# Routing weights sent along with the gathered rows, routed rows added by indexed transfers, and the maxima turned one place earlier

### What is the reference?

```python
# layer 0, experts
tkw = scores at the 8 chosen experts; tkw = tkw / (tkw.sum(-1) + 1e-20) * 2.5
combine = (one_hot(tki, 32) * tkw[..., None]).sum(1)
g = silu(einsum('th,eih->tei', h, w_gate)); u = einsum('th,eih->tei', h, w_up)
routed = einsum('tei,ehi->th', g * u * combine[:, :, None], w_down)
x = x + tanh(g_ffn[0]) * (routed + shared)
# layer 1, attention (8 batches of 256 rows in the kernel)
scores = where(abs(i - j) <= 64, q @ k.T / 4, -inf)
x = x + tanh(g_xattn[1]) * (softmax(scores) @ v @ Wo.T + bo)
```

### Which lines change?

The weights, times tanh and 2.5, are stored behind each row of `h_rows` (32 numbers more a row, 1152 bytes in place of 1024), and come with the gathered rows. In each step VectorE picks the column of the tile's expert (`tile_weights`) and scales the result on eviction; `slot_weight` is gone. Tiles 0 and 1 are still fetched to `Z` and added by VectorE, now without weights. For tiles 2 to 15 the indexed transfers add to `X` themselves; each waits until the one before it for the same tile has landed, and tiles go in rounds of two (2, 3) and four (4 to 7, 8 to 11, 12 to 15), the first eight of four in front of attention. In attention TensorE turns the maxima of the next batch in front of `values(4)`, not behind it and the query projection. VectorE's loop over the expert steps is written out, with the constants behind step 7 of it. Left out of the diff below are names of rooms, the turning of each tile's expert number to all partitions, and counts of semaphores.

```diff
@@ -372,7 +377,13 @@
         GATED, RANKED, LISTED = 1, 2, 3
         SECOND, OFFS, HOT = 1, 2, NT + 3
         BIASES, LIST_OUT = HOT + 1, HOT + 2
-        G_BASE, IN_BASE, ROWS_BASE = 32 * BODIES, 64 * B, 64
+        G_BASE, ROWS_BASE = 32 * BODIES, 64
+
+        def landed(t):
+
+            return 64 + 128 * (t // 4 - (0 if t % 4 >= 2 else 1))
+
+        IN_BASE = [landed(NT - 4 + n) + 128 for n in range(4)]
 
 
         GATES_AFTER, FIRST_UNITS = (3, 5), (5, 7)
...
@@ -467,14 +478,18 @@
             def store_rows(q):
 
                 sp.wait_ge(rows_lo_done, 2 * q + 2)
-                sp.dma_start(h_rows[4 * P * q:4 * P * q + 4 * P, :].rearrange("(c p) n -> p c n", c=4),
-                             H16[:, 4 * q:4 * q + 4, :]).then_inc(h_stored, 16)
+                sp.dma_start(h_rows[4 * P * q:4 * P * q + 4 * P, 0:D].rearrange("(c p) n -> p c n", c=4),
+                             H16[:, 4 * q:4 * q + 4, :].bitcast(I32)).then_inc(h_stored, 16)
 
             for m in range(RAWS, NE):
                 sp.wait_ge(raw_split[m % RAWS], m // RAWS)
                 sp.dma_start(raw[m % RAWS], wexp[m, :, :]).then_inc(raw_loaded[m % RAWS], 16)
                 if m in (6, 8, 10, 12):
                     store_rows((m - 6) // 2)
+                if m == 22:
+                    sp.wait_ge(weights_ready, 1)
+                    sp.dma_start(h_rows[:, D:HROW // 2].rearrange("(c p) n -> p c n", c=NT),
+                                 w8.bitcast(I32).rearrange("p (c n) -> p c n", c=NT)).then_inc(w_stored, 16)
 
             def load_piece(n, split):
 
...
@@ -645,33 +663,47 @@
             pool.wait_ge(h_stored, 64)
             pool.wait_ge(gate_up_done, UNITS)
             pool.wait_ge(logits_done, 1)
+            pool.wait_ge(w_stored, 16)
             for s in range(TPAIRS):
+                if s == 3:
+                    pool.wait_ge(raw_split[3], (NE - 4) // RAWS + 1)
+                    pool.wait_ge(raw_split[4], (NE - 5) // RAWS + 1)
                 if s >= BODY:
                     pool.wait_ge(g_turned, s - BODY + 1)
+                    pool.wait_ge(w_taken, s - BODY + 1)
                 for j in range(2):
                     a = 2 * s + j
                     nc.gpsimd.indirect_dma_start(
-                        out=G[:, s % BODY, 2 * D * j:2 * D * j + 2 * D], out_offset=None, in_=h_rows,
+                        out=G[s % BODY][:, HROW * j:HROW * j + HROW].bitcast(I32), out_offset=None, in_=h_rows,
                         in_offset=bass.IndirectOffsetOnAxis(ap=token_of[:, a:a + 1], axis=0))\
                         .then_inc(g_loaded[s % BODY], 16)
                 if s == TPAIRS // 2:
                     head_selector()
 
-            def fetch(b, g):
-
-                if b:
-                    pool.wait_ge(z_added, 16 * (b - 1) + 4 * g + 4)
-                t = 2 * b + g // 2
+            def fetch(g):
+
+                t = g // 2
                 for k in range(4 * (g % 2), 4 * (g % 2) + 4):
                     nc.gpsimd.indirect_dma_start(
-                        out=Z[:, (g // 2) * TOP_K + k, :], out_offset=None, in_=y_rows,
+                        out=Z[:, t * TOP_K + k, :], out_offset=None, in_=y_rows,
                         in_offset=bass.IndirectOffsetOnAxis(ap=slot_of[:, t * TOP_K + k:t * TOP_K + k + 1], axis=0))\
                         .then_inc(z_moved[g], 16)
+
+            def add_fetched(tiles, first, last):
+
+                for k in range(first, last):
+                    for t in tiles:
+                        pool.wait_ge(z_moved[t % 4], landed(t) + 16 * k)
+                        nc.gpsimd.indirect_dma_start(
+                            out=X[:, t, :], out_offset=None, in_=y_rows,
+                            in_offset=bass.IndirectOffsetOnAxis(ap=slot_of[:, t * TOP_K + k:t * TOP_K + k + 1], axis=0),
+                            compute_op=ALU.add).then_inc(z_moved[t % 4], 16)
 
             for q in range(BODY):
                 pool.wait_ge(y_stored[q], 16 * BODIES)
             for g in range(4):
-                fetch(0, g)
+                fetch(g)
+            pool.wait_ge(added, NC)
 
             def keys_lo(b):
                 pool.wait_ge(kh_done, b + 1)
...
@@ -697,12 +729,13 @@
                                         H2[:, n, :, 0:D], ALU.subtract).then_inc(r2_lo_done, 1)
 
             def attend(b, par):
-                if b + 3 < B:
-                    fetch(b + 3, 0)
-                    fetch(b + 3, 1)
+                fours = range(8 + 4 * (b // 2), 12 + 4 * (b // 2))
+                half = 4 * (b % 2)
+                if b < 4:
+                    add_fetched(fours, half, half + 2)
                 add_bias(b)
-                if b + 3 < B:
-                    fetch(b + 3, 2)
+                if b < 4:
+                    add_fetched(fours, half + 2, half + 3)
                 if b + 2 < B:
                     inverse_root(7 + b, 2 * b + 4, 2 * b + 6)
                     keys_lo(b + 2)
...
@@ -712,24 +745,22 @@
                     inverse_root(6 + B, FIRST_TILES, FFN_EARLY)
                 if b + 1 < B:
                     values_lo(b + 1, 1 - par)
-                if b + 3 < B:
-                    fetch(b + 3, 3)
+                if b < 4:
+                    add_fetched(fours, half + 3, half + 4)
                 if b >= B - 2:
                     for n in range(3):
                         rows2_lo(3 * (b - B + 2) + n)
 
-            fetch(1, 0)
+            add_fetched((2, 3), 0, 2)
             inverse_root(5, 0, 2)
-            for g in range(1, 4):
-                fetch(1, g)
+            add_fetched((2, 3), 2, TOP_K)
             keys_lo(0)
             values_lo(0, 0)
-            fetch(2, 0)
-            fetch(2, 1)
+            add_fetched(range(4, 8), 0, 3)
             inverse_root(6, 2, 4)
-            fetch(2, 2)
-            fetch(2, 3)
+            add_fetched(range(4, 8), 3, 6)
             keys_lo(1)
+            add_fetched(range(4, 8), 6, TOP_K)
             for b in range(B):
                 attend(b, b % 2)
 
...
@@ -1360,6 +1391,9 @@
                 step.wait()
                 step.inc(nc.vector.tensor_scalar(tB[:, :], tB[:, :], tgw[:, 2:3], SCALE, ALU.mult, ALU.mult))
                 step.wait()
+                w_of = w8.rearrange("p (t e) -> p t e", e=E)
+                nc.vector.tensor_tensor(w_of, w_of, tB[:, :].unsqueeze(2).broadcast_to([P, NT, E]), ALU.mult)\
+                    .then_inc(weights_ready, 1)
 
             def slot_numbers():
 
...
@@ -1418,20 +1454,10 @@
                                             ALU.is_equal).then_inc(one_a_ready, 1)
                 dve.wait_ge(erow_turned, 1)
                 nc.vector.tensor_copy(offs[:, EPAD:EPAD + TILES], ps[0:1, 3, 0:TILES]).then_inc(offs_ready, 1)
+                step.inc(nc.vector.tensor_copy(tile_e[:, :], ps[:, 3, 0:TILES]))
+                step.wait()
                 dve.wait_ge(ones_used, NT)
                 nc.vector.tensor_copy(token_of, ps[:, 1, 0:TILES]).then_inc(list_ready, 1)
-
-            def slot_weight(k):
-
-                by_tile = slots.rearrange("p (t e) -> p t e", e=E)
-                of_tile = sc.rearrange("p (t e) -> p t e", e=E)
-                step.inc(nc.vector.tensor_tensor(of_tile, by_tile, tops[:, :, k:k + 1].broadcast_to([P, NT, E]),
-                                                 ALU.is_equal))
-                step.wait()
-                step.inc(nc.vector.tensor_tensor(sc, sc, w8, ALU.mult))
-                step.wait()
-                step.inc(nc.vector.tensor_reduce(weight_of[:, :, k], of_tile, AX.X, ALU.add))
-                step.wait()
 
             def add_shared(c):
 
...
@@ -1518,11 +1544,28 @@
                 since(dve, dn_done, s - 1)
                 nc.vector.tensor_copy(HTt[q % 2], ps16[6 + q % 2][:, 0:4 * P]).then_inc(ht_done, 1)
 
+            def tile_weights(s):
+
+                of_row = G[s % BODY].bitcast(F32).rearrange("p (j n) -> p j n", j=2)
+                since(dve, y_done, s - BODY + 1)
+                since(dve, w_taken, s - 1)
+                for j in range(2):
+                    at = 2 * (s % BODY) + j
+                    last = nc.vector.scalar_tensor_tensor(
+                        masked_w[:, (at % 4) * E:(at % 4) * E + E], expert_no[:, :], tile_e[:, 2 * s + j:2 * s + j + 1],
+                        of_row[:, j, D:D + E], ALU.is_equal, ALU.mult, accum_out=slot_w[:, at:at + 1])
+                last.then_inc(w_taken, 1)
+
             def tile_out(s, q, uses):
 
                 dve.wait_ge(dn_done, s + 1)
+                dve.wait_ge(w_taken, s + 1)
                 since(dve, y_stored[q % BODY], 16 * uses)
-                nc.vector.tensor_copy(Y[:, q % BODY, :], ps[:, 4 + q % 2, :]).then_inc(y_done, 1)
+                for j in range(2):
+                    at = 2 * (q % BODY) + j
+                    last = nc.vector.tensor_scalar(Y[:, q % BODY, j * D:j * D + D], ps[:, 4 + q % 2, j * D:j * D + D],
```

(88 more changed lines are left out.)

### Where does the old version spend its time?

The page is one execution under the profiler, slowest core; times in us unless marked ns, Lnnn a source line. Parts: engine busy times, 40 slices in busy tenths (PEclk is TensorE's granted clock), DMA queues, the critical chain, the costliest instruction groups (busy, mean ns, idle before and its releaser), DMA issues.

```text
span 1030.4 us, 22111 instructions
## 1 busy us (share of the span) xinstructions
PE 785.1 (76%) x7596; PEld 567.6 (55%) x7597; DVE 723.0 (70%) x1567; ACT 488.0 (47%) x772; POOL 509.2 (49%) x485
## 2 busy tenths in 40 slices
PE   4277287799899999513878678686876799999995
PEld 3134165677777777301555445453544457678884
DVE  6985788755555555667788786787877566757774
ACT  4577754455555555422745354453554523224332
POOL 4767517566676663468565383644112332306631
PEclk9568559999999999755899586686878699999998
DMA  7164405475555559554222021111000001112210
GB/s 267 45 207 138 138 11 155 135 248 171 167 162 173 171 156 152 194 171 140 76 68 59 26 67 42 57 50 34 2 1 32 32 1 42 63 46 82 80 52 22
DMA packets 50871, 101.34 MB, mean 98 GB/s; under 512 B 8112, under 2 KB 30640, under 8 KB 50672
## 3 DMA queue, kind: packets, MB, share of 16 engines
q0 software_dynamic: 16416, 44.85, 16.3%
q1 hardware_dynamic: 34384, 55.52, 16.2%
HBM read 70.72 MB, written 29.62 MB: 97 GB/s over the span
## 4 chain that ended last, share of the span: by engine, by line
PE 52%; DVE 26%; issue 8%; POOL 6%; ACT 4%; DMA 2%; SPq 0%; DVEq 0%; ACTq 0%; POOLq 0%
PE ps L1966 13%; PE ps L1967 12%; PE ps L1968 12%; DVE X L1662 4%; PE ps L2092 3%; POOL HT L666 3%; PE ps L2117 3%; DVE ew_raw L1638 3%; DVE nm L1598 2%; PE ps L2260 2%; DVE shift L1677 1%; PE ps L2228 1%; DVE stats L1139 1%; PE ps L2250 1%; PE ps L2074 1%
## 5 line engine op out<-in xcount | busy, mean ns | idle before, releaser
L653 POOL DMA_INDIRECT HT<-h_rows,decs x160 | 157.1, 982 | 119.6 <-PE ps L2092 58.0
L666 POOL DMA_INDIRECT HT<-y_rows,slot_of x128 | 135.6, 1059 | 121.3 <-DVE X L1662 64.9
L1503 DVE SCALAR_TENSOR_TENSOR prod<-ps,act_s 128x256 f32<-128x256 f32 x80 | 33.9, 424 | 103.1 <-ACT act_s L939 102.9
L933 ACT ACTIVATE stage<-ps 128x1024 f16<-128x1024 f16 x80 | 81.7, 1022 | 43.5 <-PE ps L2092 41.7
L1966 PE MATMUL ps<-big,stage 128*128 x320 | 87.9, 275 | 0.2 <-issue 0.2
L1967 PE MATMUL ps<-big,stage 128*128 x320 | 87.7, 274 | 0.0
L1968 PE MATMUL ps<-big,stage 128*128 x320 | 87.7, 274 | 0.0
L1044 ACT ACTIVATE TM<-ps 128x768 f32<-128x768 f32 x64 | 51.6, 807 | 69.0 <-PE ps L2260 68.4
L1966 PE MATMUL ps<-big 128*128 128x256 f16 x240 | 69.6, 290 | 11.2 <-DVE big L1270 9.7
L1966 PE MATMUL ps<-big,H_hi 128*128 (+1 forms) x272 | 74.2, 273 | 4.0 <-DVE H_lo L1796 2.5
L1598 DVE TENSOR_REDUCE nm<-ps 128x4 f32<-128x768 f32 x64 | 60.9, 951 | 22.9 <-PE ps L2233 22.6
(11 more groups left out here) (413 smaller groups left out, 2487.1 us busy)
## 6 DMA issues: line engine op xcount, KB each, us to landing
y_rows<-HT SPq DMA_DIRECT2D x80, 256.0 KB
ew_raw<-in_wexp SPq DMA_DIRECT2D x14, 384.0 KB, 3.5
qa<-in_wexp SPq DMA_DIRECT2D x13, 384.0 KB, 3.4
TM<-in_wrest SPq DMA_DIRECT2D x9, 480.0 KB, 3.9
pc_raw<-in_wexp SPq DMA_DIRECT2D x7, 384.0 KB, 3.6
HT<-h_rows,decs POOLq DMA_INDIRECT x160
ew_raw<-in_wrest SPq DMA_DIRECT2D x5, 480.0 KB, 4.0
TM<-in_ctx SPq DMA_DIRECT2D x4, 512.0 KB, 8.6
```

Source lines behind the costliest of these rows:

```text
L653: nc.gpsimd.indirect_dma_start(out=G[:, s % BODY, 2 * D * j:2 * D * j + 2 * D], out_offset=None, in_=h_rows, in_offset=bass.IndirectOffset ...
L666: nc.gpsimd.indirect_dma_start(out=Z[:, (g // 2) * TOP_K + k, :], out_offset=None, in_=y_rows, in_offset=bass.IndirectOffsetOnAxis(ap=slot ...
L933: nc.scalar.activation(gT[:, q % 2, :], ps16[q % 2], ACT.Copy).then_inc(gt_done, 1)
```

### What were the times without the change?

| what | before |
|---|---|
| time of the runs, median | 1030.86 us |
| the profiled execution's own time | 1032.15 us |
| its span, and mean granted TensorE clock | 1030.4 us, 0.847 |
| TensorE busy | 785.1 us (76%) |
| VectorE busy | 723.0 us (70%) |
| ScalarE busy | 488.0 us (47%) |
| GpSimd busy | 509.2 us (49%) |
| chain that ended last, by engine | PE 52%, DVE 26%, issue 8%, POOL 6%, ACT 4%, DMA 2% |

### What did the forecast say?

TensorE was taken to pace the expert stage, GpSimd the start of attention, VectorE and TensorE the batches after. 1031 - 5 + 16 - 26 - 7 = 1009, set to 1013 us because gains may meet other waits; range 996 to 1038.

### What happened to the run time?

Run time went up by 6.9%.

The changed kernel took 1106.07 us (median of 4 runs, 1101.57 to 1107.43) against 1032.52 us for the kernel before in the same comparison: a ratio of 1.0695, 95% interval 1.0668 to 1.0722. Predicted were 1013 us, with a range of 996 to 1038.

The account below looks back on a forecast made before the run.

Parts of the forecast that it names:

- 5 us gained were forecast: Expert stage: VectorE's slot-weight picking goes, and its idle time should hold the added weight operations and scaled eviction; 5 us gained.
- The step that failed: Expert stage: VectorE's idle time should hold two small weight operations and a split, scaled eviction per step; 5 us gained.
- 16 us lost were forecast: Start of attention: GpSimd's 76 transfers instead of 60 move batch 0's inverse root from 526.6 to 543; 16 us lost.
- the 1.4 us from plain fetches: Start of attention: sixteen fetches take GpSimd 22.4 us from 424.84, 1.4 us each.
- rounds of four 5 us: Start of attention: eight rounds of four for tiles 4 to 7 at 5 us, 40 us.
- 44 transfers for which 56 us were forecast: Start of attention: eight rounds of four, 40 us, and twelve transfers more, 16 us.
- the 4 forecast: Start of attention: eight rounds of two for tiles 2 and 3 at 4 us, 32 us.
- The strongest way to the other side: Before batch 0's inverse root: accumulating rounds take 6.5 us, adding about 37 us; time about 1045 us, slower 0.16.
- 33 us gained were forecast: Attention batches: 26 us from additions gone in five batches, 7 us from maxima turned first in seven.
- 26 us in five batches: Batches up to batch 5: additions hold 5.3 us of the chain in each; five batches lose them, 26 us.
- 7 us more for the maxima turned in front of the query projection: Attention batches: maxima turned first save 1 us of VectorE's 5 us wait in each of seven batches, 7 us.
- The last two batches, for which the prediction also counted a gain: End of attention: the maxima's 1 us a batch was counted in seven batches, the additions' gain in five only.

### Why was the prediction wrong?

The change makes the kernel 7% slower (1106.07 us against 1032.52; 1013 were predicted) for two reasons, and each costs more than everything that it gains. In the expert stage the buffers of the gathered rows come free a step later: 42 us in the profiled run, 47 to 51 in the three other kernels that have the late release. At the start of attention GpSimd needs 1.86 us from one accumulating transfer to the next where a plain one takes 1.25, and it has 76 transfers ahead of the point that batch 0 waits for, not 60; together 47 us. With both undone, and the rest of the change left in, the kernel took 1031.91 us, ratio 0.9991 (interval 0.9972 to 1.001).

**The expert stage: 5 us gained were forecast, 42 us were lost.** The prediction counted VectorE's work against VectorE's idle time, and there was room for it: with the same work in this stage and the late release alone put right, VectorE was busy 190 of 277 us. The step that failed was to look only at how busy VectorE is, and not at what its operations release. A gather buffer used to be refilled when TensorE had turned its rows. The weights lie in the same buffer, so GpSimd now also waits until VectorE has read them, and VectorE did that last in the step of the next pair. The ring has four buffers, and one round of it looks like this in the chain of the changed kernel (start, us, what):

```profile
325.14 0.41 DVE H_lo L1538
325.56 0.35 DVE tops L1554 x4
...
325.95 0.70 issue
326.65 0.94 POOL qa L676
327.60 0.30 issue
327.90 4.18 DMA qa<-h_rows,decs
...
332.13 0.62 PE ps L2127 x8
```

VectorE reads the weights (tops) from 325.56 to 325.95. From there it is 0.70 us to the first transfer of the pair, 1.25 to the second, and 4.18 until that has landed and TensorE can turn it: 6.6 us in all, a little more than two steps of the kernel before, whose turns stood 3.1 us apart (eight of them from 302.42 to 327.58). TensorE's turns waited 36.7 us for gathers in this stage; in the kernel before the view has 0.3 us, once. With the weights read as soon as the pair was turned, and nothing else altered, the wait fell to 6.5 us and the first fetch behind the stage came 35.0 us earlier; the kernel took 1069.99 us. The rows of 1152 bytes and VectorE's added operations were the same in that run, so they are not the main cause. They may have to do with the last 7 us, which no run took apart. The 5 us of gain show in no run: with both causes undone the first fetch still came at 429.7 us, 4.9 us later than in the kernel before.

**The front of attention: 16 us lost were forecast, 47 us were.** The count of transfers was right, the price of one was not. The prediction took the 1.4 us from plain fetches and gave rounds of four 5 us. With accumulation a round takes 4 x 1.86 = 7.4 us, and nothing is waited for in it. This alone is most of the miss: the eight rounds of four and twelve transfers more, 44 transfers for which 56 us were forecast, cost 44 x 1.86 = 82 us. With the same transfers as plain copies the part from the first fetch to the operation behind batch 0's inverse root fell from 149.4 to 119.0 us, 16.4 us above the 102.6 of the kernel before, the loss that was forecast. That it fits to the microsecond is in part luck: plain rounds of two took about 3 us there, not the 4 forecast (26.5 us for all eight, not 32), and what stands before and behind them some 6 us more. In the changed kernel the rounds of two came out as sized: 4 us forecast, 4.06 measured (504.66 to 508.72), 34.9 us for all eight where 32 were forecast (490.49 to 525.34), and there the landing does set the pace.

The strongest way to the other side that the prediction named, dearer accumulation with 37 us, came near the size of it (149.4 - 119.0 = 30.4), but not in its parts. It gave every round 6.5 us, because a transfer that adds reads and writes its target; rounds of two took 4.1 us and rounds of four 7.4, and in these it is GpSimd's issue that is dearer and sets the pace. The records show why that may be: the software queue carried 16416 packets in 342 plain transfers, 48 each (before, and again in the changed kernel with plain transfers), and 27168 with 112 of them accumulating, so 48 + 10752 / 112 = 144 packets each. The cause of the longer issue is argued from that count, not shown by itself. The Trainium skill, DMA: Bandwidth & Descriptors, section SWDGE vs HWDGE vs iDMA, says that accumulation in a transfer is to be had only from GpSimd's path, whose cores write the descriptors in software; the traces, in which all these transfers go out from GpSimd, show that GpSimd's time for one grows with it, from 0.95 to 1.55 us.

**The batches behind: 33 us gained were forecast, 15 us were.** The prediction took all that the additions held of the chain as gained, 26 us in five batches, and 7 us more for the maxima turned in front of the query projection. Both terms were too large. With the additions off VectorE alone, the maxima behind as before, the five batches took 201.4 us, not 216.1: 14.7 of the 26 us. With the maxima in front as well they took 201.2, so with the additions gone their order gives nothing there. With VectorE's additions kept, now without weights, and the maxima in front, they took 207.6. (Of the 8.5 us from 216.1 to 207.6, up to 4.8 may come from the cheaper addition, 425 ns against 485, sixteen times in each of five batches; the same attention took 209.0 in another profile.) That both shorten much of the same wait is argued from these numbers. What then stands on the chain is the query projection with the queries' eviction, rounding and split behind it, 1.58, 1.07 and 1.30 us, which neither part of the change touches. The last two batches, for which the prediction also counted a gain, and all behind them took 287.0 us against 286.9.

What was left of the forecast gain was 15 us, all of it in the five batches, and the losses were 89.

### What carries over to other kernels?

An operation that fits into an engine's idle time can still be dear if it holds a buffer: ask of every operation that is added what waits for it to end, and put a read of a shared buffer as near to the buffer's arrival as it can stand. Price a transfer by its form, not by its bytes: a form that the profile before does not show has no price there, and should get a range of its own in the sum. What an operation holds of the chain is not what its removal gives: of 26 us of additions 14.7 came. And two changes that shorten the same wait are not summed.

### What was not expected of the hardware?

An accumulating indirect transfer of 128 rows of 1 KB holds GpSimd for 1.55 us where a plain one of the same rows takes 0.95, and has landed 3.8 us after its issue began where that takes 2.8 (medians of the transfers whose landing the trace has), so 0.6 of the 1.0 us is GpSimd's:

```profile
L697 POOL DMA_INDIRECT X<-y_rows,slot_of x112: 1543/1554/2256, 490.5 to 740.6; - x112
...
DMA to landing us min/median/max: 3.7/3.8/4.4
```

```profile
L697 POOL DMA_INDIRECT X<-y_rows,slot_of x112: 942/957/1957, 500.0 to 722.3; - x112
...
DMA to landing us min/median/max: 2.7/2.8/5.2
```

The first is the changed kernel, the second the one with plain transfers (duration in ns, least, median and most, and the first and last start). A gather whose buffer was released by VectorE began 0.70 us after the release.
